# A graph network on one core: where a finished graph's residual, statistics and normalising are issued

**Profiler page.** The page is one execution under the profiler, slowest core; times in us unless marked ns, Lnnn a source line. Parts: engine busy times, 40 slices in busy tenths (PEclk is TensorE's granted clock), DMA queues, the critical chain, the costliest instruction groups (busy, mean ns, idle before and its releaser), DMA issues.

```text
span 555.4 us, 7447 instructions
## 1 busy us (share of the span) xinstructions
PE 522.8 (94%) x2288; PEld 422.8 (76%) x2288; DVE 437.7 (79%) x737; ACT 353.2 (64%) x568; POOL 214.6 (39%) x161
## 2 busy tenths in 40 slices
PE   5998999999999999999999999999999999999970
PEld 4566888888877888788887888788887788878850
DVE  3997667666988898876888988887788888896666
ACT  3855777647777766756876676755976866354412
POOL 0043333333266333233265532324365633334332
PEclk9998999999999999999999999999999999999985
DMA  7952356345722167365551166435471123223312
GB/s 227 394 196 76 103 187 223 94 133 189 257 104 77 62 214 236 96 187 165 195 210 57 57 208 218 141 115 177 166 280 38 58 76 115 94 76 114 99 35 79
DMA packets 79808, 80.93 MB, mean 146 GB/s; under 512 B 3656, under 2 KB 63648, under 8 KB 79776
## 3 DMA queue, kind: packets, MB, share of 16 engines
q1 hardware_dynamic: 79504, 80.41, 43.6%
q10 hardware_dynamic: 272, 0.13, 0.1%
HBM read 60.08 MB, written 20.45 MB: 145 GB/s over the span
## 4 chain that ended last, share of the span: by engine, by line
DVE 44%; PE 14%; ACT 12%; issue 11%; DMA 11%; POOL 6%; DVEq 1%; SPq 0%; POOLq 0%; ACTq 0%
DMA low<-bounce 9%; DVE y L931 6%; DVE hT_lo L827 5%; PE p_S L472 5%; ACT work L676 5%; DVE work L1120 5%; DVE S_lo L827 4%; DVE work L1126 4%; DVE hT L943 4%; ACT adj_hi L621 3%; DVE work L884 3%; POOL work L1243 3%; DVE nat_lo L827 3%; POOL work L1239 3%; ACT nat_hi L621 2%
## 5 line engine op out<-in xcount | busy, mean ns | idle before, releaser
L1239 POOL TENSOR_TENSOR work<-hT,work 128x512 f32<-128x512 f32 x63 | 83.3, 1322 | 286.4 <-ACT work L676 286.4
L472 PE MATMUL p_S<-adj_hi,nat_hi 128*128 128x512 f32 x480 | 187.4, 390 | 0.0
L472 PE MATMUL p_S<-adj_hi,nat_lo 128*128 128x512 f32 x480 | 186.9, 389 | 0.0
L472 PEld LDWEIGHTS p_S<-adj_hi,nat_lo 128*128 128x128 f32 x480 | 90.2, 188 | 18.5
L472 PEld LDWEIGHTS p_S<-adj_hi,nat_hi 128*128 128x128 f32 x480 | 90.1, 188 | 18.5
L1243 POOL TENSOR_TENSOR work<-work 128x512 f32<-128x512 f32 x63 | 89.6, 1422 | 4.9
L676 ACT ACTIVATE work<-work,bias 128x512 f32<-128x512 f32 x63 | 45.4, 721 | 68.2 <-DVE work L1126 64.2
L1120 DVE SCALAR_TENSOR_TENSOR work<-p_hn,bias,work 128x512 f32<-128x512 f32 x62 | 46.4, 748 | 43.1 <-ACT work L676 42.9
L884 DVE STREAM_TRANSPOSE work<-hT 128x512 f32<-128x512 f32 x62 | 69.1, 1114 | 2.1
L621 ACT ACTIVATE S_hi<-p_S 128x512 fp32r<-128x512 f32 x64 | 37.8, 591 | 42.1 <-PE p_S L472 36.2
L943 DVE TENSOR_TENSOR hT<-work 128x512 f32<-128x512 f32 x63 | 43.2, 686 | 27.0 <-POOL work L1243 27.0
(11 more groups left out here) (149 smaller groups left out, 925.7 us busy)
## 6 DMA issues: line engine op xcount, KB each, us to landing
adj_in<-in_adj_dram SPq DMA_DIRECT2D x64, 512.0 KB, 6.3
bounce<-work SPq DMA_DIRECT2D x62, 256.0 KB, 2.0
low<-bounce SPq DMA_DIRECT2D x62, 256.0 KB, 2.7
x_in<-in_x_dram SPq DMA_DIRECT2D x8, 512.0 KB, 5.8
y<-in_x_dram SPq DMA_DIRECT2D x8, 512.0 KB, 4.2
out_dram<-y SPq DMA_DIRECT2D x7, 512.0 KB, 4.8
y<-in_L_gnn_w_ih_dram SPq DMA_DIRECT2D x2, 192.0 KB, 3.3
y<-in_L_gnn_w_hh_dram SPq DMA_DIRECT2D x2, 192.0 KB, 3.9
```

The costliest lines, as they stand in the source:

```text
L472: last = nc.tensor.matmul(p_S[h][:, :], part[:, s, j], adj_hi[:, s, j, half(h)], start=(j == 0 and part is nat_hi), stop=(j == NB - 1 and ...
L1239: nc.gpsimd.tensor_tensor(t_sb[:, h], hT[:, s, half(h)], n_sb[:, h], ALU.subtract).then_inc(d_sub, 1)
```

**Starting point.**

| what | before |
|---|---|
| time, median of 3 (lowest to highest) | 556.23 us (554.79 to 556.64) |
| profiled execution: its time, its span | 557.25 us, 555.4 us |
| PE busy | 522.8 us, 94% |
| DVE busy | 437.7 us, 79% |
| ACT busy | 353.2 us, 64% |
| POOL busy | 214.6 us, 39% |
| DVE normalising (L931) | 48 parts, 47.9 us |
| ACT checks of the adjacency (L648) | 56, 58.5 us |
| mean granted clock of TensorE | 0.983 |

**Task.**

```python
def reference(x, adj, nodemask, weight, w_ih, w_hh, b_ih, b_hh):   # adj: (8, 1024, 1024)
    h = x                                                           # (8, 1024, 128)
    for i in range(4):
        hw = einsum('bnc,cd->bnd', h, weight[i])
        m = einsum('bjn,bjd->bnd', adj, hw)
        gx = m @ w_ih[i].T + b_ih[i]
        gh = h @ w_hh[i].T + b_hh[i]
        xr, xz, xn = split(gx, 3)
        hr, hz, hn = split(gh, 3)
        r, z = sigmoid(xr + hr), sigmoid(xz + hz)
        n = tanh(xn + r * hn)
        h = (1 - z) * n + z * h
    y = x + h * nodemask[:, :, None]
    return (y - mean(y)) / sqrt(var(y) + 1e-5)                      # over the channels
```

**Patch.** A finished graph's residual goes behind the sum that TensorE waits for (first half) and behind the new state (second half). Its statistics are issued in single parts over steps 0 to 2, its moments in steps 1 and 2, and DVE then makes `shift` = -mean * rstd. The normalising itself goes from DVE to ACT, as Identity with scale and bias, in steps 3 and 4; the stores and the load of `y` follow it. In ACT's stream the places of the checks, the adjacency copies and the take-back are others. The last step of the last pair keeps its order.

```diff
@@ -87,7 +87,7 @@
         vare = sb("vare", [P, 2, NB])
         mhalf = sb("mhalf", [P, NB])
         rstd = sb("rstd", [P, 2, NB])
-        shift = sb("shift", [P, NB])
+        shift = sb("shift", [P, 2, NB])
 
 
         p_S = [ctx.enter_context(nc.psum_tensor(f"p_S{h}", [P, H], F32)) for h in range(2)]
@@ -334,16 +334,16 @@
                     if g in (2, 3):
                         if not last:
                             next_adj(p, 0, first, range((g - 2) * HB, (g - 1) * HB))
-                        if g == 3 and not first:
-                            store(p - 1, 0)
                     elif g == 4:
                         if first:
 
                             sp.wait_ge(start_tr, L)
-                        load_y(p, 0, first)
+                        else:
+                            store(p - 1, 0)
                     elif g == 5:
                         if not first:
                             store(p - 1, 1)
+                        load_y(p, 0, first)
                     elif g == STEPS - 2:
                         load_y(p, 1, first)
                     if last:
@@ -685,10 +685,20 @@
                 act.wait_ge(h_new, HS * p + 2 * g + h + 1)
                 copy(hT_hi[:, g % 2, half(h)], hT[:, g % 2, half(h)]).then_inc(h_hi_made, 1)
 
+            def scale_blocks(s, blocks):
+                for j in blocks:
+                    last = nc.scalar.activation(y[:, s, j], y[:, s, j], ACT.Identity, bias=shift[:, s, j:j + 1],
+                                                scale=rstd[:, s, j:j + 1])
+                return last
+
+            def normalise(p, s, blocks):
+                act.wait_ge(shift_made, 2 * p + s + 1)
+                last = scale_blocks(s, blocks)
+                if blocks.stop == NB:
+                    last.then_inc(y_normed, 1)
+
             def normalise_former(blocks):
-                for j in blocks:
-                    last = nc.scalar.activation(y[:, 0, j], y[:, 0, j], ACT.Identity, bias=shift[:, j:j + 1],
-                                                scale=rstd[:, 0, j:j + 1])
+                last = scale_blocks(0, blocks)
                 if blocks.stop == NB:
                     last.then_inc(y0_normed, 1)
 
@@ -704,7 +714,7 @@
                 gate(n_sb[:, 0], t_sb[:, 0], t_add, n_act, ACT.Tanh, b_n, p, k)
                 s_high(p, g, 1)
                 k += 1
-                act.wait_ge(shift_made, 1)
+                act.wait_ge(shift_made, B - 1)
                 normalise_former(range(0, NB // 4))
                 free_turned(p, g, 1, False)
                 act.wait_ge(r_done, HS * p + k + 1)
@@ -730,10 +740,10 @@
                     places = ((),) * 4
                     if g == 0:
                         graph_of = (p, 1)
-                        places = ((), (0,), (2, 4), (6,)) if first else ((), (4, 5), (6, 7), ())
+                        places = ((), (0,), (2, 4), (6,)) if first else ((4, 5), (6,), (7,), ())
                     elif g == STEPS - 2 and not last:
                         graph_of = (p + 1, 0)
-                        places = ((), (0,), (1,), (2, 3, 4, 5))
+                        places = ((), (0,), (1, 2), (3, 4, 5))
                     elif g == STEPS - 1 and not last:
                         graph_of = (p + 1, 0)
                         places = ((6,), (7,), (), ())
@@ -743,39 +753,50 @@
                             take_adj(*graph_of, j, first and g == 0)
                         if g and checks:
                             check_adj(*checks.pop(0))
-
-                    if l == 0 and not (first and g == 0):
+                        if g in (3, 4) and not first:
+                            blocks = (range(0, 2), range(0), range(2, 5), range(5, NB))[n]
+                            if len(blocks):
+                                normalise(p - 1, g - 3, blocks)
+
+                    early = first and g == 0
+                    if l == 0 and not early:
                         take_xT(p, s)
                     s_high(p, g, 0)
+                    if not early:
+                        fill(0)
                     if 1 <= g <= STEPS - 2:
                         h_high(p, g - 1, 1)
                     if g == 0:
                         split_x(p, 1, first)
                     elif g == STEPS - 1 and not last:
                         split_x(p + 1, 0, False)
-                    fill(0)
+                    if early:
+                        fill(0)
                     s_high(p, g, 1)
-                    if 1 <= g <= STEPS - 2:
-                        take_back(p, g - 1, 0)
-                    fill(1)
+                    if early:
+                        fill(1)
                     for h in range(2):
                         k = 2 * g + h
                         free_turned(p, g, h, first)
                         gate(r_sb[:, h], p_r[:, :], r_done, r_act, ACT.Sigmoid, bsum[:, G * l:G * l + 1], p, k)
                         gate(z_sb[:, h], p_z[:, :], z_done, z_act, ACT.Sigmoid, bsum[:, G * l + 1:G * l + 2], p, k)
                         if h == 0 and 1 <= g <= STEPS - 2:
-
-                            take_back(p, g - 1, 1)
+                            take_back(p, g - 1, 0)
+                        if h == 1 and not early:
+                            fill(1)
                         gate(n_sb[:, h], t_sb[:, h], t_add, n_act, ACT.Tanh, bias[:, 0, G * l + 2:G * l + 3], p, k)
                         if h == 0:
-                            fill(2)
-                            if g == STEPS - 1 and not last:
-                                take_adj(p + 1, 1, 0)
+                            if 1 <= g <= STEPS - 2:
+                                take_back(p, g - 1, 1)
+                            if early:
+                                fill(2)
                     if l < L - 1:
                         h_high(p, g, 0)
+                    if not early:
+                        fill(2)
                     fill(3)
                     if g == STEPS - 1 and not last:
-                        for j in range(1, 4):
+                        for j in range(0, 4):
                             take_adj(p + 1, 1, j)
 
             split_w_hh(0)
@@ -888,7 +909,7 @@
                 dve.wait_ge(nat_hi_made, HS_IN * p + 2 * g + h + 1)
                 lo(natural(nat_lo, g % 2, h), back[:, h], natural(nat_hi, g % 2, h)).then_inc(nat_split, 1)
 
-            def residual(p, s, h, measured=True):
+            def residual(p, s, h):
 
                 if h == 0:
                     dve.wait_ge(y_loaded[s], 16 * (p + 1))
@@ -900,8 +921,6 @@
                     last = nc.vector.scalar_tensor_tensor(after, back[:, h, :, i], mask[:, bass.ds(col, 1)], after,
                                                           ALU.mult, ALU.add)
                 last.then_inc(y_added, 1)
-                if measured:
-                    measure(p, s, h)
 
             def measure(p, s, h):
 
@@ -925,13 +944,15 @@
                 dve.wait_ge(y_aggr, 2 * p + s + 1)
                 nc.vector.tensor_scalar(vare[:, s], mv[:, s, :, 1], EPS, None, ALU.add).then_inc(var_eps, 1)
 
-            def normalise(p, s, blocks):
+            def graph_moments(p, s):
+                for h in range(2):
+                    moments(s, h)
+                variance_eps(p, s)
+
+            def make_shift(p, s):
                 dve.wait_ge(rstd_made, 2 * p + s + 1)
-                for j in blocks:
-                    last = nc.vector.tensor_scalar(y[:, s, j], y[:, s, j], mv[:, s, j, 0:1], rstd[:, s, j:j + 1],
-                                                   ALU.subtract, ALU.mult)
-                if blocks.stop == NB:
-                    last.then_inc(y_normed, 1)
+                nc.vector.scalar_tensor_tensor(shift[:, s], mv[:, s, :, 0], -1.0, rstd[:, s], ALU.mult,
+                                               ALU.mult).then_inc(shift_made, 1)
 
             def s_low(p, g, h):
                 dve.wait_ge(s_hi_made, HS * p + 2 * g + h + 1)
@@ -1020,6 +1041,7 @@
                 new_state(p, g - 1, 1)
                 turn(p, g - 1, 1)
                 residual(p, 0, 0)
+                measure(p, 0, 0)
                 gated(p, k, 0, whole)
                 candidate(p, k, 0, whole)
                 wait_stats(p, 0, 0)
@@ -1027,12 +1049,11 @@
                 s_low(p, g, 1)
                 new_state(p, g, 0)
                 residual(p, 0, 1)
+                measure(p, 0, 1)
                 wait_stats(p, 0, 1)
                 moments(0, 1)
                 variance_eps(p, 0)
-                dve.wait_ge(rstd_made, B - 1)
-                nc.vector.scalar_tensor_tensor(shift[:, :], mv[:, 0, :, 0], -1.0, rstd[:, 0], ALU.mult,
-                                               ALU.mult).then_inc(shift_made, 1)
+                make_shift(p, 0)
                 last_half_residual(p)
 
                 k += 1
@@ -1076,11 +1097,6 @@
                         if not checks:
                             mask_first()
 
```

(52 more changed lines are left out.)

**After the run.** Change in run time: -1.3%.

| | before | after |
|---|---|---|
| time, median (lowest to highest) | 556.16 us (554.79 to 556.64) | 549.12 us (547.18 to 549.29) |
| ratio, 95% interval | | 0.9869 (0.9841 to 0.9898) |
| profiled execution: time, span | 557.25 us, 555.4 us | 549.29 us, 547.5 us |
| PE busy | 522.8 us | 515.9 us |
| DVE busy | 437.7 us | 397.9 us |

The kernel is 7.0 us faster, 1.3%. The starts of the pairs in PE's timeline after answer to the earlier trace rows.

The account below looks back on a forecast made before the run. The prediction took TensorE, 94% busy, to bound the steady part. From 556.2 us it took off 8 us of stalls and added 1.4 us for ACT's new work: 549.6 us, range 547.0 to 554.0.

Parts of the forecast that it names:

- TensorE bounds, freed time elsewhere is worth nothing: Steady part: TensorE is 94% busy and bounds it; DVE's freed time as such, 47.9 us of normalising, is worth nothing.
- The change removes about 8 of 9 us of stalls in pairs 1 to 3: Pairs 1 to 3: stalls and slow restarts cost about 9 us together, of which the change should remove about 8.
- ACT's new work gives back 1.4: ACT: stalls at the sigmoid, 0.7 us in each of pairs 1 and 2, add 1.4 us to the time.
- Where a graph ends, DVE's residual and statistics hold up p_hn, and ACT's adjacency copies hold up hT_lo: Graph's end: residual (1.58 us) and statistics precede the multiply freeing p_hn; two adj_hi copies put off hT_lo.
- DVE's normalising as a cause of the stalls in steps 3 and 4: Steps 1 to 4: normalising two parts takes up to 2.79 us of DVE, one place where TensorE's stalls fall.
- ACT's wait for bounced data: Steps 1 to 4: ACT waits for bounced data ahead of the sigmoid that frees p_r.
- The forecast's longest stall at p_r: Steps 1 to 4, where DVE normalises: the longest stall of TensorE was given as 0.81 us.
- ACT's backlog behind step 3 costs 0.7 us in each of pairs 1 and 2: Two checks and six parts, about 4.9 us, make S_hi's copy 2 us late: 0.7 us stall; none in the last pair.
- its slower alternative: ACT's backlog stalls steps 3 to 5, some 9 us; GpSimd keeps graph ends late, 6 us saved: 559 us; slower 0.06.

Follow-up runs that it names:

- DVE's half alone: Kernel before, with only DVE's residual, statistics, moments and take-back moved, normalising on DVE in steps 2 to 5, ACT's stream as before: 558.07 us, ratio 1.0061.
- ACT's half alone: Kernel before, with only ACT's checks, adjacency copies and take-back moved, and DVE's take-back behind its sums: 556.09 us, ratio 1.0022.
- DVE's part: Changed kernel with residual, statistics and moments again ahead of and between DVE's two gate operations, normalising still on ACT: 558.77 us, ratio 1.005.
- ACT's part undone: Changed kernel with ACT's checks, adjacency copies and take-back where they stood before, normalising still on ACT, DVE's order as changed: 557.08 us, ratio 1.0034.

**Why the time was as predicted, and where the reasons were not.**

**Main cause.** TensorE bounds the kernel, and the change takes out its stalls of 0.1 to 1 us, which come from work that stands in ACT's or DVE's stream ahead of the operation TensorE waits for. The larger part is the take-back of bounced data: before, ACT waited for the DMA ahead of the sigmoid that frees p_r, the bank of the first gate. With the take-back alone moved, on ACT behind the sigmoids and the tanh and on DVE behind the sums before the tanh, the kernel took 551.42 us, ratio 0.9926 (0.9903 to 0.995), against 0.9869 (0.9841 to 0.9898) for the full change: about 4.1 of 7.3 us on a base of 556. By the starts of the pairs it is 4.6 of 6.5 us.

The rest is the graph's end, the steps 7, 0 and 1 where a finished graph's residual and statistics and the next graph's adjacency copies stand, and it needs DVE's order and ACT's together. With DVE's half alone the ratio was 1.0061; with ACT's half alone, which holds the take-back too, 1.0022 (0.9999 to 1.0046); and with DVE's part or ACT's part undone in the changed kernel 1.005 or 1.0034. Each engine's new order delays what the other, in its old order, has ahead of TensorE's operand. So ACT's checks and copies, moved on top of the take-back, cost 4.7 us as long as DVE kept its residual ahead.

**TensorE bounds, freed time elsewhere is worth nothing.** Right. DVE's busy time fell by 39.8 us and the kernel gained 7.0; with DVE doing its 48 parts again (36.0 us) and the rest of the change in place, the gain stayed, at 0.9849. The limit of this layout shows in that run: a middle pair took 125.22 us, against the 125.1 or so that the pace of matmuls and transposes asks for. The chain that ended last, before and after, by engine:

```profile
DVE 44%; PE 14%; ACT 12%; issue 11%; DMA 11%; POOL 6%; DVEq 1%; SPq 0%; POOLq 0%; ACTq 0%
```

```profile
PE 78%; DVE 9%; DMA 5%; issue 3%; ACT 3%; SPq 2%; POOL 1%; DVEq 0%; ACTq 0%; POOLq 0%
```

**The change removes about 8 of 9 us of stalls in pairs 1 to 3, and ACT's new work gives back 1.4.** The net was right, 6.5 us against 6.6, and both terms were too large. Beside the run with the normalising left on DVE, which took 375.9 us for these three stretches and shows no stall in them, the kernel before took 385.3 us, 9.4 more, and the kernel after 378.8, 2.9 more. Of the 2.9, 0.9 us is what ACT's new work gives back (below). The other 2.0 us is in pair 3, most of it a stall of 1.27 us for hT_lo, the low part of the new state, in step 1, which the forecast took as removed (below). So 7.4 us went and not 8. Pairs 1 and 2 gained 2.54 and 3.05 us net and pair 3 only 0.9.

**Where a graph ends, DVE's residual and statistics hold up p_hn, and ACT's adjacency copies hold up hT_lo.** Right for both: with DVE's order alone the stall at p_hn went, 1.0 us in all, and with ACT's places those for hT_lo, 1.5 us in all. What wasn't counted is that either alone lengthens a wait elsewhere: to 3.3 us at p_r and to 6.8 us at p_hn.

**DVE's normalising as a cause of the stalls in steps 3 and 4.** This step failed. The forecast named two causes of these stalls, DVE's normalising and ACT's wait for bounced data, and moved both; the second is enough. With the take-back alone moved, DVE still normalised between those sums in steps 1 to 4, and no stall at p_r was left. With all of the change but the normalising, which stayed on DVE, the kernel took 548.14 us, 0.9849 (0.9813 to 0.9886), not to be told from the full change. Whether the normalising's move would help while the take-back stands where it was isn't shown. Nor do all stalls lie where DVE normalises (steps 1 to 4): step 6 of pairs 1 and 2 was 0.3 us long too, with a wait of 1.11 us for bounced data ahead of ACT's sigmoid in pair 1. The forecast's longest stall at p_r, 0.81 us, is that of pair 1; pair 2 has one of 0.83. In the trace before, in step 3 of pair 1, ACT stood 1.36 us for the bounced data (a wait that only ACT's timeline shows, not the rows of DVE's that the forecast went by), then did the tanh, and so GpSimd's two operations, from 213.50 to 216.17, fell on DVE's normalising, which took 2.80 us for two parts. That the delay then went down the chain to the sigmoid of step 4 is read from the order of the streams, and agrees with its stall going away below.

```profile
210.14 0.68 ACT L676 ACTIVATE work<-p_z,bsum 128x512 f32<-128x512 f32 x1
212.18 0.63 ACT L621 ACTIVATE nat_hi<-low 128x512 fp32r<-128x512 f32 x1 [1.36 <-DMA low<-bounce]
212.72 0.71 ACT L676 ACTIVATE work<-work,bias 128x512 f32<-128x512 f32 x1
```

```profile
213.46 2.80 DVE L931 TENSOR_SCALAR y<-y,mv,rstd 128x128 f32<-128x128 f32 x2
```

```profile
213.50 1.30 POOL L1239 TENSOR_TENSOR work<-hT,work 128x512 f32<-128x512 f32 x1 [8.53 <-ACT work L676]
```

With the take-back moved, the same tanh stands ahead of the second half's copy and starts 1.75 us behind the z sigmoid instead of 2.58:

```profile
209.12 0.69 ACT L676 ACTIVATE work<-p_z,bsum 128x512 f32<-128x512 f32 x1
209.71 0.62 ACT L621 ACTIVATE nat_hi<-low 128x512 fp32r<-128x512 f32 x1
210.87 0.73 ACT L676 ACTIVATE work<-work,bias 128x512 f32<-128x512 f32 x1 [0.54 <-DVE work L1123]
211.81 0.63 ACT L621 ACTIVATE nat_hi<-low 128x512 fp32r<-128x512 f32 x1 [0.21 <-DMA low<-bounce]
```

DVE's normalising took 1.71 us there, and its next multiply waited for ACT, not the other way round:

```profile
211.35 1.71 DVE L930 TENSOR_SCALAR y<-y,mv,rstd 128x128 f32<-128x128 f32 x2
214.16 0.75 DVE L1117 SCALAR_TENSOR_TENSOR work<-p_hn,bias,work 128x512 f32<-128x512 f32 x1 [1.10 <-ACT work L676]
```

The Trainium skill, page "Trainium Architecture — The Big Picture", section "Inside one NeuronCore", says that each engine has an instruction stream of its own and that they meet only through semaphores. The traces agree as to the streams: ACT's 2.54 us for bounced data, in the changed kernel with ACT's old places, held back a sigmoid that did not need that data.

**ACT's backlog behind step 3 costs 0.7 us in each of pairs 1 and 2.** The mechanism was right and the size too high. The p_r matmul of step 4 starts 0.46 us late in pair 1 (223.50, where the matmul before it started at 222.81 and the pace is 0.227), of which its row gives 0.30 as the wait, and 0.25 us late in pair 2. With the slow restarts these steps last 0.57 and 0.36 us longer than in the run with the normalising on DVE, together 0.9 instead of 1.4. In pair 3, without checks, nothing is lost there, as forecast. ACT's part cost 0.481 us on the mean, but parts in a row overlap: three took 1.25 us, so two checks and six parts took 4.4 us (215.00 to 219.39) and not 4.9.

```profile
216.04 1.25 ACT L690 ACTIVATE y<-y,shift,rstd 128x128 f32<-128x128 f32 x3
217.19 1.04 ACT L648 ACTIVATE low_words<-adj_in 128x1024 bf16<-128x1024 uint16 x1
218.14 0.19 ACT L648 ACTIVATION_READ_ACCUMULATOR low_words<-adj_in  x1
218.24 1.25 ACT L690 ACTIVATE y<-y,shift,rstd 128x128 f32<-128x128 f32 x3
219.39 0.57 ACT L621 ACTIVATE S_hi<-p_S 128x512 fp32r<-128x512 f32 x1
```

**What the sum left out: the residual beside GpSimd.** The forecast named GpSimd at the graph's end only in its slower alternative. There it was to hold up every graph's end, with ACT's backlog costing over a microsecond in steps 3 to 5; the backlog cost 0.9 us in all, and the graph's end stayed late in one pair of three. In step 0 of pair 3 DVE first waited 0.55 us for the bounced data, and then the four parts took 3.28 us, over the very time of GpSimd's two operations; in step 0 of pair 2, where the data was there, they were nearly through when GpSimd began and took 1.13. That put off the second half's multiply, and down the chain hT_lo, for which TensorE waited 1.27 us; the chain is read from the order of the streams. Why the data came later in pair 3 isn't shown. DVE's timeline, and under it GpSimd's:

```profile
414.35 3.28 DVE L921 SCALAR_TENSOR_TENSOR y<-low,mask,y 128x128 f32<-128x128 f32 x4 [0.55 <-DMA low<-bounce]
417.55 0.74 DVE L1137 SCALAR_TENSOR_TENSOR work<-p_hn,bias,work 128x512 f32<-128x512 f32 x1
```

```profile
414.70 1.42 POOL L1256 TENSOR_TENSOR work<-hT,work 128x512 f32<-128x512 f32 x1 [4.80 <-ACT work L676]
416.19 1.29 POOL L1260 TENSOR_TENSOR work<-work 128x512 f32<-128x512 f32 x1
```

So the total came right in part by luck: 7.4 us removed instead of 8 and 0.9 given back instead of 1.4 nearly cancel. The profiled executions differ by another 1.56 us ahead of pair 1, which was left out of the sum; nearly all of it is the clock, which isn't put down to the change (last section).

**What to carry to other kernels.**

When TensorE is 94% busy, look not at the busy time of the other engines but at the order in each stream: a wait for a DMA, or work with slack, that stands ahead of the operation which frees TensorE's bank is paid in full once the slack is used up. Moving such work on one engine can lengthen the wait on another whose order stayed, so halves of a reordering are to be judged together: here each alone gained nothing, although ACT's half holds the take-back, which gained 4.1 us by itself. And before an operation is moved to another engine to relieve one, move what waits for data first; the relief may not be needed.

**What the runs showed of the hardware.**

**DVE and GpSimd block each other.** One residual part (two tensors from SBUF) takes 346 ns in the median and up to 1458 ns beside a GpSimd operation of 1.42 us. Their mean went from 369 to 511 ns with the change, which put more of them beside GpSimd. One line of the kernel after, L921, ns min/median/max:

```profile
L921 DVE SCALAR_TENSOR_TENSOR y<-low,mask,y x56: 339/346/1458, 145.2 to 528.4; 128x128 f32<-128x128 f32 x56
```

The Trainium skill, page "SBUF — State Buffer", section "Who interferes with whom", says that a DVE instruction with two SBUF inputs contends with a GpSimd instruction that reads SBUF, and that the contention is an exclusive lock on the ports they share. The trace agrees: the longest part lasted about as long as GpSimd's 1.42 us.

**TensorE's clock can fall after a stall of 1.9 us, and need not.** Both kernels stall for 1.90 us on an adjacency block in pair 0. In the profiled execution of before, the matmuls behind it started 0.43 us apart, with a granted clock of 0.56 over the stretch, near the lower level of 1.2 GHz; after, they kept to 0.23 us and the granted clock was 1.00. The windows' columns are stretch, length, busy us of PE, PEld, DVE, ACT and POOL, granted clock, DMA share, GB/s; first before, then after.

```profile
44.90:48.30 3.40, 3.40 (x10) 2.65 (x9) 2.48 (x4) 0.19 (x1) 1.44 (x2) 0.56 0.44 149
```

```profile
44.90:48.30 3.40, 3.19 (x14) 2.31 (x13) 3.15 (x5) 1.10 (x2) 1.24 (x1) 1.00 0.47 154
```

It cost 1.6 us (eight intervals, 0.2 us longer each). The run with the normalising left on DVE showed it too, with the same stall and order in pair 0, so it isn't put down to the change. In the changed kernel with residual and statistics back ahead of the gates' sums it came again behind stalls at p_hn of 2.08 us (pair 0) and 1.90 us (pair 1), with a granted clock of 0.67 and 0.57 over the 4 us from there, and not behind one of 1.93 us (pair 2), at 1.00. What decides whether the clock falls wasn't settled here.
